# Last layer of a four-layer network: the threshold search takes two extra steps in rounds 7 and 13 and ends in round 16, and the kept tokens are chosen ahead of the last round's product

## The chip, the cores and the metric

The kernel runs on one core of one Trainium2 chip. The metric is the device time of one execution in microseconds, the median of several. The engines are named as in the profile: PE (matrix products), DVE (vector), ACT (activations), POOL (gathers and scatters), SP (issues the plain DMAs).

## The reference

Four layers work on 2 x 1024 tokens of 256 features; each adds the result of a conditioning part followed by a feed-forward part. Only the last feed-forward part matters here (16 experts):

```python
cap = math.ceil(CAP_FACTOR * bt / n)       # 1.25 * 2048 / 16 = 160
probs = softmax(einsum('btd,dn->btn', x, Wg))
top1_val, top1_idx = probs.max(-1), probs.argmax(-1)
masked = where(top1_idx == arange(n)[:, None], top1_val, -inf)
vals, idx = top_k(masked, cap)              # at most 160 tokens of each expert
xe = x_flat[idx]
out = gelu(xe @ W1 + b1) @ W2 + b2
y = x_flat.at[idx].set(out)                 # a token that is not kept stays x_flat
x = x + y
```

So each token goes to its best expert; an expert keeps the 160 tokens with the highest probability; a kept token gets the expert's output, a dropped one its own input again.

## The kernel before

The tokens lie in SBUF as 16 tiles of 128. For the last feed-forward part every token is computed, kept or not, and which are kept is found beside it.

**The products.** Tokens are gathered by expert into 20 rounds of 128 rows; a round has four lanes of 32 rows, and each lane has one expert. In round r PE does up(r), the first product (L2974, 16 matmuls), ACT applies the activation, PE turns the hidden tile (L2983, four transposes), DVE copies it from PSUM (L3098, tile hT, called hT(r) below), PE does down(r), the second product (L2999, 32 matmuls), ACT copies the result out (L3063), and POOL scatters it to a table in HBM (L2939). PE's order in round r is: bias of up(r), up(r), turn of hidden r-1, turn of the rows of r+1, bias of down(r-1), down(r-1). The weights of the four lanes are copied from a ring in SBUF to the lanes' own tiles, two quarters of up on DVE (L3105) and two on ACT (L3050); of the four of down DVE copies one in even rounds and two in odd ones (L3113), ACT the rest (L3058). The expert numbers of the round after next are read into registers (L2881).

**The search.** The smallest probability that an expert keeps is found bit by bit, 26 bits, for all 16 experts at once. A step n is a call of `try_bit`: DVE reads the sum of the last tally (L3126, L3128), tries the next bit (L3130), compares (L3131) and counts per partition (L3134); PE then sums over the partitions (L3005). The table `tally_at` says which sum is taken where: spot 0 of round r is inside up(r), spot 1 inside down(r-1). Even rounds have both, odd rounds spot 1 alone, so the 26 sums end with spot 0 of round 18. On DVE the step that reads spot 1's sum stands in the middle of round r, the one that reads spot 0's sum at the end of round r-1.

**The end.** `rank_even` (L3138 to L3142) marks the tokens above the threshold and those equal to it, `sum_surely` (L3009 to L3013, PE) counts them over the partitions, `choose_kept` (L3150 to L3156) makes one number per token, `keep`, and its complement `drop`. `add_dropped` (L3160) adds the input of the dropped tokens to the 16 tiles. When the last scatter has landed, SP loads the results back in four chunks of 512 KB (L1517), DVE adds them times `keep` (L3208, 16 instructions, four per chunk), and each chunk is stored to the output (L2914).

All queues are written out by hand: each engine runs its instructions in the order of its block, and waits on semaphores that the others raise.

Of the kernel before, what the change touches and what calls it, by code (L numbers as in the profile page):

```python
# [51 lines left out]
def build(nc, a, out):  # L52
    ctx = ExitStack()
    with ctx:
# [2756 lines left out]
        def half_ffn3():  # L2811


            E, NF, LANES, rounds = E3, 4, LANES0, ROUNDS3
            W, UP, DOWN, AHEAD = P // LANES, KD * FU, NF * D, 10
            tally_at, n = {}, 0
            for r in range(1, rounds):
                for spot in range(r % 2, 2):
                    if n <= TOP_BIT:
                        tally_at[r, spot] = n  # L2820
                        n += 1
            y = as_tokens(fc)
            with ExitStack() as own:
# [68 lines left out]
                with nc.Block() as block:  # L2892
# [51 lines left out]
                    def _(pe):  # L2944
# [33 lines left out]
                        def turn_hidden(r):  # L2978
                            pe.wait_ge(raw, r + 1)
                            if r >= 2:  # L2980
                                pe.wait_ge(hid_c, r - 1)
                            for f in range(NF):
                                last = pe.transpose(psum[:, 4 + r % 2, f * P:(f + 1) * P], h[:, r % 2, f * P:(f + 1) * P],  # L2983
                                                    ident[:])
                            last.then_inc(hid_t, 1)

                        def down_product(r):
                            if r >= 2:
                                pe.wait_ge(outc, r - 1)
                            add_bias(psum[:, 2 + r % 2, 0:D], r, FU, D)  # L2990
                            if (r + 1, 1) in tally_at:
                                sum_tally(tally_at[r + 1, 1])
                            pe.wait_ge(hid_c, r + 1)
                            pe.wait_ge(act_down, r + 1)
                            pe.wait_ge(dve_down, r + 1)
                            for f in range(NF):
                                for g in range(LANES):
                                    lo = f * P + g * W
                                    last = pe.matmul(psum[g * W:(g + 1) * W, 2 + r % 2, 0:D], hT[:, r % 2, lo:lo + W],  # L2999
                                                     own_down[:, g, f * D:(f + 1) * D], start=False, stop=(f == NF - 1))  # L3000
                            last.then_inc(down, 1)
# [5 lines left out]
                        def sum_surely():  # L3007
                            pe.wait_ge(certain, 1)
                            pe.matmul(psum[:, 7, 0:E], ones16[:], surely[:], start=True, stop=True).then_inc(sure, 1)  # L3009
                            pe.wait_ge(counted, 1)  # L3010
                            pe.matmul(psum[:, 7, E:E + E * NT], tri_less[:], even[:].rearrange("p e g -> p (e g)"),
                                      start=True, stop=False)
                            pe.matmul(psum[:, 7, E:E + E * NT], ones[:], cum[:].rearrange("p e g -> p (e g)"),  # L3013
                                      start=False, stop=True).then_inc(placed, 1)
# [9 lines left out]
                        for r in range(rounds):  # L3024
                            pe.wait_ge(chosen, 1 if r == 0 else 2)
                            up_product(r)
                            if r >= 1:
                                turn_hidden(r - 1)
                            if r + 1 < rounds:
                                turn_rows(r + 1)  # L3030
                            if r >= 1:
                                down_product(r - 1)
                        turn_hidden(rounds - 1)
                        down_product(rounds - 1)
                        sum_surely()

                    @block.scalar
                    def _(act):
# [52 lines left out]
                    def _(dve):  # L3091
                        link = chain(dve, order)

                        def turned_hidden(r):
                            dve.wait_ge(hid_t, r + 1)
                            if r >= 2:
                                dve.wait_ge(down, r - 1)
                            dve.tensor_copy(hT[:, r % 2, :], psum[:, 4 + r % 2, :]).then_inc(hid_c, 1)  # L3098
# [23 lines left out]
                        def try_bit(n):  # L3122

                            if n:
                                dve.wait_ge(summed, n)
                                link(dve.tensor_scalar(enough[:], psum[:, 7, 0:E], float(CAP), float(1 << (TOP_BIT + 1 - n)),  # L3126
                                                       ALU.is_ge, ALU.mult))
                                link(dve.tensor_tensor(cut[:], cut[:], enough[:], ALU.bitwise_or))  # L3128
                            if n <= TOP_BIT:
                                link(dve.tensor_scalar(cand[:], cut[:], 1 << (TOP_BIT - n), None, ALU.bitwise_or))  # L3130
                                link(dve.tensor_tensor(above[:], val[:], cand[:].bitcast(F32).unsqueeze(2).to_broadcast(  # L3131
                                    [P, E, NT]), ALU.is_ge))
                                with nc.allow_low_precision(reason="counts of at most 16 are exact"):
                                    dve.tensor_reduce(tally[:], above[:], AX_X, ALU.add).then_inc(tallied, 1)  # L3134

                        def rank_even():
                            limit = cut[:].bitcast(F32).unsqueeze(2).to_broadcast([P, E, NT])
                            dve.tensor_tensor(over[:], val[:], limit, ALU.is_gt)  # L3138
                            link(dve.tensor_tensor(even[:], val[:], limit, ALU.is_equal))
                            with nc.allow_low_precision(reason="counts of at most 16 are exact"):  # L3140
                                dve.tensor_reduce(surely[:], over[:], AX_X, ALU.add).then_inc(certain, 1)
                            dve.tensor_tensor_scan(cum[:].rearrange("p e g -> p (e g)"),  # L3142
                                                   runs0[:, 0:E, :].rearrange("p e g -> p (e g)"),
                                                   even[:].rearrange("p e g -> p (e g)"), 0.0, ALU.mult, ALU.add
                                                   ).then_inc(counted, 1)

                        def choose_kept():
                            dve.wait_ge(sure, 1)
                            dve.wait_ge(placed, 1)
                            link(dve.tensor_scalar(room[:], psum[:, 7, 0:E], -1.0, float(CAP), ALU.mult, ALU.add))  # L3150
                            link(dve.tensor_tensor(kept[:], psum[:, 7, E:E + E * NT].rearrange("p (e g) -> p e g", e=E),
                                                   room[:].unsqueeze(2).to_broadcast([P, E, NT]), ALU.is_lt))
                            link(dve.tensor_tensor(kept[:], kept[:], even[:], ALU.mult))
                            link(dve.tensor_tensor(kept[:], kept[:], over[:], ALU.add))
                            link(dve.tensor_reduce(keep[:], kept[:].rearrange("p e g -> p g e"), AX_X, ALU.add))
                            link(dve.tensor_scalar(drop[:], keep[:], -1.0, 1.0, ALU.mult, ALU.add))  # L3156
# [31 lines left out]
                        for r in range(rounds):  # L3188
                            if r >= 1:
                                turned_hidden(r - 1)  # L3190
                            if r + 1 < rounds:
                                fill_up(r + 1, experts[r + 1])
                            if (r, 1) in tally_at:
                                try_bit(tally_at[r, 1] + 1)
                            if r >= 1:
                                fill_down(r, experts[r])
                            if r + 2 < rounds:
                                experts.append(experts_of(dve, r + 2))
                            if (r + 1, 0) in tally_at:
                                try_bit(tally_at[r + 1, 0] + 1)  # L3200
                        turned_hidden(rounds - 1)
                        rank_even()
                        choose_kept()
                        add_dropped(0, NT)
                        for i in range(NT):
                            if i % TPC == 0:
# [6 lines left out]
        def layer3():  # L3213
            half_cond(3, wr3c, bias3, ("g3",), [(0, c) for c in range(NCH)], 3, a["l3c_routed"], 1.0 / 3.0, None)
            half_ffn3()
# [70 lines left out]
```

## Time and profile before

| what | value |
|---|---|
| median of 3 runs | 1571.78 us (1570.13 to 1575.46) |
| profiled execution | 1574.17 us, of which 1572.5 us are the profiled span |
| PE busy | 1367.5 us (87%) |
| DVE busy | 982.7 us (62%) |
| ACT busy | 732.2 us (47%) |
| POOL busy | 415.6 us (26%) |
| DMA | 202.40 MB, mean 129 GB/s |

Shares over the whole span say little of this change, since it touches the last 150 us alone. What counts there is the chain of waits (which piece of work released the next) and the timeline of PE and DVE.

### The profile page before, as it was taken

The page shows a single profiled execution, that of the slowest core. Times are in us where ns is not written, and L with a number is a line of the kernel's source. Part 1 is how long each engine was busy: PE and PEld are TensorE (multiplying, and loading weights), DVE is VectorE, ACT ScalarE, POOL GpSimd, SP SyncE. Part 2 cuts the span into 40 slices and gives each one's busy share as a digit, 9 for nine tenths or more (in the row PEclk, how much of TensorE's full clock was granted, in tenths as well). Part 3 has the DMA queues.
Part 4 walks back from the last instruction along what each step waited for, and adds up shares of the span by engine and source line. Part 5 has one row for each costly group of instructions (what it writes and reads, how often), then busy time and mean ns, then how long its engine had stood idle before and what let it go on. Part 6 is the DMA issues. An engine that isn't in the chain of part 4 may idle for free. (4 is left out here: it accounts for less than half of the span.)

```text
span 1572.5 us, 26959 instructions
## 1 busy us (share of the span) xinstructions
PE 1367.5 (87%) x8941; PEld 1033.9 (66%) x8941; DVE 982.7 (62%) x1712; ACT 732.2 (47%) x1066; POOL 415.6 (26%) x348
## 2 busy tenths in 40 slices
PE   7988879764798999798999999999897889956994
PEld 4753333532588988577888888888786679832442
DVE  5766767424754455655777777777465744367876
ACT  3366768212333333333655555555333223326993
POOL 0702222000262420020233333333100444404321
PEclk9999999855899999999999999999999999967997
DMA  4448983452322350150212220220131233353653
GB/s 165 139 161 325 368 326 112 174 181 94 134 88 94 132 185 1 54 227 1 94 37 98 108 107 28 108 107 22 49 113 51 107 117 130 112 181 122 201 173 121
DMA packets 84239, 202.40 MB, mean 129 GB/s; under 512 B 10721, under 2 KB 57698, under 8 KB 77954
## 3 DMA queue, kind: packets, MB, share of 16 engines
q1 hardware_dynamic: 69312, 160.21, 28.8%
q0 software_dynamic: 14784, 40.39, 7.5%
q8 instruction: 78, 1.28, 0.3%
q14 instruction: 63, 0.52, 0.1%
q10 hardware_dynamic: 2, 0.00, 0.0%
HBM read 157.58 MB, written 42.99 MB: 128 GB/s over the span
## 5 line engine op out<-in xcount | busy, mean ns | idle before, releaser
L661 POOL DMA_INDIRECT results<-sb_big,sb_s_out_row x63 | 133.2, 2115 | 457.0 <-ACT sb_big L887 293.2
L961 DVE TENSOR_TENSOR sb_h_split<-sb_big,sb_h_split 128x2048 fp32r<-128x2048 f32 x78 | 178.5, 2289 | 86.8 <-ACT sb_h_split L956 86.8
L956 ACT CAST sb_h_split<-sb_big 128x2048 fp32r x78 | 146.7, 1903 | 33.8 <-issue 32.4
L852 PE MATMUL ps<-sb_big,sb_e_hT 128*128 x624 | 141.0, 379 | 1.1 <-DVE sb_e_hT L1009 1.1
L1101 ACT COPY sb_g_space<-sb_big 128x1024 f32 x120 | 118.5, 1044 | 41.1 <-DMA sb_big<-in_l_routed 22.4
L324 PE MATMUL ps<-sb_h_split 128*128 128x512 f32 x312 | 133.5, 428 | 3.8 <-issue 2.8
L1101 DVE COPY sb_g_space<-sb_big 128x1024 f32 x168 | 108.1, 697 | 43.6 <-DMA sb_big<-in_l_routed 20.7
L852 PEld LDWEIGHTS ps<-sb_big,sb_e_hT 128*128 128x128 f32 x624 | 118.2, 190 | 18.5 <-issue 1.3
L326 PE MATMUL ps<-sb_h_split 128*128 128x512 f32 x312 | 123.8, 397 | 0.0
L1511 POOL DMA_INDIRECT sorted_in<-sb_big,sb_p_slots x64 | 70.1, 1096 | 202.2 <-DVE sb_p_slots L1330 167.2
L325 PE MATMUL ps<-sb_h_split 128*128 128x512 f32 x312 | 123.4, 395 | 0.0
L324 PE MATMUL ps<-sb_g_split,sb_g_ws 128*128 128x512 f32 x256 | 104.5, 408 | 12.8 <-DVE sb_g_product L524 8.4
L1141 PE MATMUL ps<-sb_g_space,sb_e_rT 128*32 128x512 f32 x768 | 94.6, 610 | 14.8 <-issue 7.5
L623 POOL DMA_INDIRECT results<-sb_big,sb_p_out_row x78 | 76.4, 980 | 113.2 <-DVE sb_big L765 112.6
L325 PE MATMUL ps<-sb_g_split,sb_g_ws 128*128 128x512 f32 x256 | 101.9, 398 | 0.0
L326 PE MATMUL ps<-sb_g_split,sb_g_ws 128*128 128x512 f32 x256 | 101.7, 397 | 0.0
L650 POOL DMA_INDIRECT sb_big<-by_token,sb_s_in_row x63 | 63.7, 1010 | 136.8 <-DVE sb_s_out_row L1381 112.6
L499 ACT ACTIVATE sb_g_sg<-ps 128x512 f32<-128x512 f32 x64 | 38.1, 597 | 121.5 <-PE ps L326 121.4
L706 PEld LDWEIGHTS ps<-sb_x_rT,sb_g_sg 128*128 128x128 f32 x624 | 84.8, 199 | 10.6 <-issue 6.6
L706 PE MATMUL ps<-sb_x_rT,sb_g_sg 128*128 128x128 f32 x624 | 86.0, 283 | 6.2 <-DVE sb_g_sg L759 6.2
L324 PE MATMUL ps<-sb_g_ws,sb_g_split 128*128 128x256 f32 x256 | 73.8, 288 | 10.0 <-DVE sb_p_out_row L1381 4.6
L524 DVE TENSOR_TENSOR sb_g_product<-sb_g_sg,ps 128x512 f32<-128x512 f32 x64 | 43.8, 685 | 61.6 <-ACT sb_g_sg L499 60.6
(468 smaller groups left out, 3064.7 us busy)
## 6 DMA issues: line engine op xcount, KB each, us to landing
sb_big<-in_l_routed SPq DMA_DIRECT2D x32, 1024.0 KB, 7.3
sb_big<-in_l2f_routed SPq DMA_DIRECT2D x8, 3072.0 KB, 11.5
sb_big<-in_l_routed SPq DMA_DIRECT2D x32, 512.0 KB, 7.8
sb_big<-results SPq DMA_DIRECT2D x32, 512.0 KB, 7.2
sb_big<-sorted_in SPq DMA_DIRECT2D x18, 512.0 KB, 5.0
sb_e_ring_up<-in_l_experts SPq DMA_DIRECT2D x16, 512.0 KB
sb_e_ring_down<-in_l_experts SPq DMA_DIRECT2D x16, 512.0 KB, 5.3
by_token<-sb_big SPq DMA_DIRECT2D x12, 512.0 KB, 4.2
```

Of the source, the lines that this page charges most:

```text
L324: pe.matmul(to, w[0], x[0], start=start, stop=False)
L325: pe.matmul(to, w[0], x[1], start=False, stop=False)
L326: return pe.matmul(to, w[1], x[0], start=False, stop=stop)
L623: pool.indirect_dma_start(out=results, out_offset=bass.IndirectOffsetOnAxis(ap=places.out_row[:, j:j + 1], axis=0), in_=self.tile(j), in_o ...
L661: pool.indirect_dma_start(out=results, out_offset=bass.IndirectOffsetOnAxis(ap=places.out_row[:, j:j + 1], axis=0), in_=self.tile(j), in_o ...
L706: last = pe.matmul(psum[:, j % 2, f * P:(f + 1) * P], self.own[:, j % 2, lo:lo + P], self.rT[:, j % 2, k * P:(k + 1) * P], start=(k == 0), ...
L852: last = pe.matmul(psum[:, 7, 0:D], self.hT[:, f // TPC, f % TPC * P:(f % TPC + 1) * P], self.weight(place, 2 * KD * self.F + f * D, D), s ...
L956: act.copy(self.own[part][:, 0, :], self.raw(e, part)).then_inc(self.own_high[part], 1)
L961: dve.tensor_tensor(self.own[part][:, 1, :], self.raw(e, part), self.own[part][:, 0, :], ALU.subtract).then_inc(self.own_low[part], 1)
L1101: last = copy(self.own[part][:, g, :], here.rearrange("p s n -> p (s n)"))
L1141: last = pe.matmul(psum[g * W:(g + 1) * W, 2 * part + u % 2, :], self.rT[:, r % 2, k, g * W:(g + 1) * W], self.own[part][:, g, lo:lo + FU] ...
L1511: pool.indirect_dma_start(out=table, out_offset=bass.IndirectOffsetOnAxis(ap=slots[:, n:n + 1], axis=0), in_=rows[:, n % NT, :], in_offset ...
```

## The change

Three things are changed, all in the last feed-forward part. The table `tally_at` gives rounds 7 and 13 a sum at spot 0 too, so that the 26 sums end with spot 1 of round 16. `rank_even` moves on DVE from behind the last hT copy to the end of round 18, and `choose_kept` to the place between DVE's last weight copies and the last hT copy. `sum_surely` moves on PE from the very end to the place behind down(18), ahead of the turn of hidden 19.

```diff
-                for spot in range(r % 2, 2):
+                for spot in range(0 if r in (7, 13) else r % 2, 2):
...
                             if r >= 1:
                                 down_product(r - 1)
+                            if r == rounds - 1:
+                                sum_surely()
                         turn_hidden(rounds - 1)
                         down_product(rounds - 1)
-                        sum_surely()
...
                                 try_bit(tally_at[r + 1, 0] + 1)
+                            if r == rounds - 2:
+                                rank_even()
+                        choose_kept()
                         turned_hidden(rounds - 1)
-                        rank_even()
-                        choose_kept()
                         add_dropped(0, NT)
```

The order of PE's instructions where the sums move (L3005 is the sum of a tally, L2960 the bias, L2974 up, L2999 down): first round 7, then rounds 17 and 18.

```order
 L2999 MATMUL ps<-sb_big,sb_e_hT 32x256 x16
 L2960 MATMUL ps<-sb_e_bias_parts,sb_e_which 128x512
+L3005 MATMUL ps<-sb_e_tally,sb_e_ones 128x16
 L2974 MATMUL ps<-sb_big,sb_e_rT 32x512 x8
 L2983 MATMUL ps<-sb_ident,sb_e_h 128x128 x4
```

```order
 L2960 MATMUL ps<-sb_e_bias_parts,sb_e_which 128x256
-L3005 MATMUL ps<-sb_e_tally,sb_e_ones 128x16
 L2999 MATMUL ps<-sb_big,sb_e_hT 32x256 x16
 L2960 MATMUL ps<-sb_e_bias_parts,sb_e_which 128x512
-L3005 MATMUL ps<-sb_e_tally,sb_e_ones 128x16
 L2974 MATMUL ps<-sb_big,sb_e_rT 32x512 x8
```

Up(7) (and up(13) in the same way) now stands behind a sum, down(16) and up(18) no longer do. PE at the end, behind down(18); L2983 is the turn of hidden 19, the last L2999 down(19):

```order
 L2999 MATMUL ps<-sb_big,sb_e_hT 32x256 x16
+L3009 MATMUL ps<-sb_e_surely,sb_e_ones 128x16
+L3011 MATMUL ps<-sb_e_even,sb_tri_less 128x256
+L3013 MATMUL ps<-sb_e_cum,sb_ones 128x256
 L2983 MATMUL ps<-sb_ident,sb_e_h 128x128 x4
 L2960 MATMUL ps<-sb_e_bias_parts,sb_e_which 128x256
 L2999 MATMUL ps<-sb_big,sb_e_hT 32x256 x16
-L3009 MATMUL ps<-sb_e_surely,sb_e_ones 128x16
-L3011 MATMUL ps<-sb_e_even,sb_tri_less 128x256
-L3013 MATMUL ps<-sb_e_cum,sb_ones 128x256
```

The three counts went ahead of the last turn and the last product. DVE at the end, in the kernel after, where each line number is one or two higher (L3099 is the hT copy, L3114 the copy of down's weights, L3161 `add_dropped`):

```order
L3143 SCALAR_TENSOR_TENSOR sb_e_cum<-sb_runs,sb_e_even 128x256
L3099 COPY sb_e_hT<-ps 128x512
L3114 REGISTER_ALU
L3114 COPY sb_big<-sb_e_ring_down 128x1024
L3114 REGISTER_ALU
L3114 COPY sb_big<-sb_e_ring_down 128x1024
L3151 TENSOR_SCALAR sb_e_room<-ps 128x16
L3152 TENSOR_TENSOR sb_e_kept<-ps,sb_e_room 128x256
L3154 TENSOR_TENSOR sb_e_kept<-sb_e_kept,sb_e_even 128x256
L3155 TENSOR_TENSOR sb_e_kept<-sb_e_kept,sb_e_over 128x256
L3156 TENSOR_REDUCE sb_e_keep<-sb_e_kept 128x16
L3157 TENSOR_SCALAR sb_e_drop<-sb_e_keep 128x16
L3099 COPY sb_e_hT<-ps 128x512
```

The end of `rank_even` now stands ahead of hT(18), and the whole of `choose_kept` ahead of hT(19), which before followed the weight copies at once.

## Rows read from the trace of the kernel before

**Rows 1.** Chain of waits, last 44 us: start us, us, what it was.
```profile
1529.40 0.42 PE ps L2960
...
1549.07 1.93 PE ps L2999 x32
...
1551.65 0.45 PE ps L3013 x2
...
1552.19 0.19 DVE sb_e_room L3150
```

**Rows 2.** Timeline, last round: start us, us, engine line operation [idle before].
```profile
1544.71 1.93 PE L2999 MATMUL ps<-sb_big,sb_e_hT 128*32 128x256 f32 x32 [0.47 <-DVE sb_e_hT L3098]
...
1546.80 1.30 DVE L3113 COPY sb_big<-sb_e_ring_down 128x1024 f32 x2 [2.14 <-PE ps L2999]
...
1547.16 0.38 PE L2960 MATMUL ps<-sb_e_bias_parts,sb_e_which 48*128 48x256 f32 x1
...
1548.01 0.68 DVE L3098 COPY sb_e_hT<-ps 128x512 f32<-128x512 f32 x1
...
1549.73 0.68 DVE L3142 TENSOR_TENSOR_SCAN sb_e_cum<-sb_runs,sb_e_even 128x256 f32<-128x256 f32 x1
...
1554.60 6.42 DVE L3160 SCALAR_TENSOR_TENSOR sb_big<-sb_big,sb_e_drop 128x256 f32<-128x256 f32 x16
1561.06 6.42 DVE L3208 SCALAR_TENSOR_TENSOR sb_big<-sb_big,sb_e_keep 128x256 f32<-128x256 f32 x16
```

**Rows 3.** One line's view, the first load of the results, 1554 to 1554.6.
```profile
L1517 SPq DMA_DIRECT2D sb_big<-results x1: 378/378/378, 1554.3 to 1554.3; - x1
...
DMA to landing us min/median/max: 3.9/3.9/3.9
```

**Rows 4.** Stretches: length, PE, PEld, DVE, ACT, POOL busy, PEclk, DMA share, GB/s.
```profile
1555.00:1562.00 7.00, 0.00 (x0) 0.00 (x0) 6.96 (x19) 0.00 (x0) 0.00 (x0) 0.50 0.93 299
1563.50:1570.00 6.50, 0.00 (x0) 0.00 (x0) 3.98 (x11) 0.00 (x0) 0.00 (x0) 0.50 0.98 322
...
1554.50:1555.00 0.50, 0.00 (x0) 0.00 (x0) 0.46 (x2) 0.00 (x0) 0.00 (x0) 0.50 0.00 0
1433.00:1436.00 3.00, 2.80 (x16) 0.68 (x16) 0.06 (x1) 2.99 (x5) 2.17 (x3) 0.50 0.68 165
```

**Rows 5.** Timeline, DVE, around the seventh and eighth round of the experts.
```profile
1471.04 0.42 DVE L3134 TENSOR_REDUCE sb_e_tally<-sb_e_above 128x16 bf16<-128x256 f32 x1
1471.46 0.69 DVE L3113 COPY sb_big<-sb_e_ring_down 128x1024 f32 x1
1473.73 0.69 DVE L3098 COPY sb_e_hT<-ps 128x512 f32<-128x512 f32 x1 [1.58 <-PE ps L2983]
...
1478.45 0.18 DVE L3126 TENSOR_SCALAR sb_e_enough<-ps 128x16 int32<-128x16 f32 x1 [0.21 <-issue]
...
1479.87 0.68 DVE L3098 COPY sb_e_hT<-ps 128x512 f32<-128x512 f32 x1
```

**Rows 6.** Timeline, PE, the same stretch.
```profile
1471.18 1.92 PE L2974 MATMUL ps<-sb_big,sb_e_rT 128*32 128x512 f32 x16
...
1477.20 1.93 PE L2974 MATMUL ps<-sb_big,sb_e_rT 128*32 128x512 f32 x16
```

**Rows 7.** One line's view, DVE's register operations, 1470.9 to 1474.
```profile
L2881 DVEq FUSED_REGOPS  x4: 183/186/190, 1471.9 to 1472.7; - x4
```

**Rows 8.** Timeline, PE, round 18.
```profile
1534.91 0.49 PE L2960 MATMUL ps<-sb_e_bias_parts,sb_e_which 48*128 48x512 f32 x1
...
1535.78 1.92 PE L2974 MATMUL ps<-sb_big,sb_e_rT 128*32 128x512 f32 x16
```

**Rows 9.** Timeline, DVE, rounds 18 and 19.
```profile
1541.54 0.69 DVE L3113 COPY sb_big<-sb_e_ring_down 128x1024 f32 x1 [1.26 <-PE ps L2999]
1543.96 0.69 DVE L3098 COPY sb_e_hT<-ps 128x512 f32<-128x512 f32 x1 [1.73 <-PE ps L2983]
```

**Rows 10.** Timeline, PE, the first round.
```profile
1433.20 3.64 PE L2974 MATMUL ps<-sb_big,sb_e_rT 128*32 128x512 f32 x16 [3.34 <-DVE sb_big L3105]
```

## The prediction

> **What bounds the kernel now.** I read the chain of waits over the last 44 us first, then the timeline of the same stretch, then the landings and the DMA rate. The chain [rows 1] goes through PE in the rounds (the bias and up of round 17 begin at 1529.40), through down(19) at 1549.07, on to the counts of `sum_surely` (the last, L3013, is done at 1552.10) and then to DVE alone: `choose_kept` begins at 1552.19, `add_dropped` at 1554.60, the mixing at 1561.06, and it ends at 1567.48 [rows 1, 2]. So behind the last round DVE is what the end waits for, not the transfers: the first chunk of results is issued at 1554.3 and lands 3.9 us later, at 1558.2 [rows 3], and DVE comes to it only at 1561.06 [rows 2], 2.86 us late. The loads are done by 1562.0, the stores run from 1563.5 to 1570.0, each 7 and 6.5 us long with the DMA engines 0.93 and 0.98 busy [rows 4]. The reader should see that a DVE that is free earlier can win 2.86 us at most before it stands before the landing, and that the transfers behind that are nearly full.
>
> In the rounds, two facts matter. An odd round such as round 7 has no sum ahead of up, which begins at 1471.18; an even one has it, and up(8) begins at 1477.20, 0.16 us after the end of a tally [rows 5, 6]. And in an even round DVE is idle for 1.58 us before the hT copy [rows 5], while in the odd one the copy at 1479.87 follows a search step without a gap.
>
> **Edit 1, extra sums in rounds 7 and 13.** PE must wait in up(7) for a tally that ends at 1471.04 + 0.42 = 1471.46 [rows 5]; with the same 0.16 us up(7) begins at 1471.62 in place of 1471.18 [rows 6], 0.44 later. DVE gets a step at the end of round 6. It stands behind the register operations of the next expert numbers, the last of which starts at 1472.7 and takes 0.18 and a little [rows 7], so it begins at about 1472.97; in the odd round a step's beginning (1478.45) and the following copy (1479.87) are 1.42 us apart [rows 5]. So hT(6) begins at 1472.97 + 1.42 = 1474.39 in place of 1473.73 [rows 5]: 0.66 late. That is more than the 0.44 of PE, so it decides. Behind it the next DVE work (copies, step, next tally) is what up(8) waits for, without slack, so it is kept: 2 x 0.66 = +1.32. Bounds: if something later had slack, nothing; if the whole step of about 1.5 us (1478.45 to the tally's end) came on top, 2 x 1.5 = +3.0. I take 1.32, since each of its pieces is a row.
>
> **Edit 2, no sums in rounds 17 and 18.** Up(18) begins at 1535.78, its bias at 1534.91 [rows 8]; in round 17, without a sum, the bias takes 0.42 in the chain [rows 1], so up(18) could begin at 1535.33: -0.45. The sum that leaves down(16) was not what it waited for: 0. A bound below is -0.45 - 0.18 (one such PE sum), above 0.
>
> **Edit 3, `rank_even` at the end of round 18.** DVE's copy there ends at 1541.54 + 0.69 = 1542.23 and hT(18) begins at 1543.96 [rows 9], a hole of 1.73 us. `rank_even` takes from the end of hT(19), 1548.69, to 1550.41 [rows 2]: 1.72 us. It just fits: 0, at most +0.3 for its waits on itself. What hides it is the wait for PE's turn of hidden 18; had that come earlier the 1.7 us would be on the path.
>
> **Edit 4, `sum_surely` and `choose_kept` ahead of the last round's product.** Measure from the start of down(18), 1544.71 [rows 2]. Down(19) to the visible counts is 1552.19 - 1549.07 = 3.12 us [rows 1]; DVE's weight copies end at 1548.10 [rows 2], 3.39 behind down(18), so PE's part is covered and `choose_kept` begins at about +3.41. It takes 1554.60 - 1552.19 = 2.41 us [rows 1, 2]. Then comes hT(19) at +5.82; from an hT copy to the product is 0.75 (1543.96 to 1544.71) [rows 2, 9], so down(19) begins at +6.57. Before, it began 1549.07 - 1544.71 = 4.36 behind. This edit delays the last product by 2.21 us. The copy hT(19) is queued behind `choose_kept`, and down(19), its result, its scatter and all four loads wait for that copy. The slack that hT(19) had, 1549.07 - 1548.01 - 0.75 = 0.31, is in this already. Bounds: 2.41 - 0.31 = 2.1, if `choose_kept` follows the weight copies without any seam, and 2.6, if PE's counts come 0.4 later than the weight copies end.
>
> So down(19) begins 1.32 - 0.45 + 2.21 = 3.08 us later.
>
> **A clock that may fall.** PE now idles ahead of down(19): the bias (0.38 at 1547.16) ends at 1547.54 [rows 2]. With the counts ahead of it and the shift it would end near 1549.6 and the product begin at 1552.1, some 2.5 us idle. In round 0 PE was idle 3.34 us ahead of the 16 matmuls of an up product, and these took 3.64 us at a granted clock of 0.50, the level of 1.2 GHz, against 1.92 at full [rows 4, 6, 10]. At the end the last matmul is done at 1552.10 and the clock is 0.50 from 1554.5 on [rows 1, 4]. The new idle time lies at this edge. Down(19) takes 1.93 us [rows 1]; at half clock 1.93 more. I take half of it, +0.9, with 0 and +1.9 as bounds.
>
> **The tail.** `add_dropped`, 6.42 us, now runs from the hT copy, 0.7 us ahead of down(19), and ends about 5.7 behind its start, while the first chunk lands 1558.2 - 1549.07 = 9.1 behind: hidden. Mixing starts at the landing, which is -2.86 against the old chain. But the stores then come earlier than the loads are done. In the old run loads ended at 1562.0 and stores took 6.5 us [rows 4]; back to back they end at 1568.5 instead of 1570.0: -1.5. Which of the two holds depends on whether stores run beside loads. I take -1.8, near the second, since the DMA engines are 0.93 to 0.98 busy in both stretches. The Trainium skill, "DMA: Bandwidth & Descriptors", section "Queues, rings and completion order", says that on each DMA engine the descriptors of a ring are consumed in ring order; loads and stores are both issued from SP, so by it the first store goes behind the fourth load, which speaks against the change's full gain. By that rule this term is -1.5, without it -2.86. The old trace has no load beside a store and does not show it.
>
> **Sum.** 3.08 + 0.9 - 1.8 = +2.2 us. The profiled execution would go from 1574.17 to about 1576.4; it lies 2.4 us above the median of 1571.78, and the same difference on the median gives 1574.0. What this kernel's measurement can tell from no change is 0.3%, 4.7 us, so the forecast is "no change that can be measured", slightly on the slow side.
>
> **Rivals.**
>
> *A. The hidden work wins.* The extra steps of rounds 7 and 13 fall into the 1.58 us holes [rows 5] without delaying anything, the clock holds, and stores run beside loads: -0.45 + 2.21 - 2.86 = -1.1, giving 1570.7. For it speaks the hole in the even rounds; against it the register operations that end at 1472.9 [rows 7], which leave only 0.8 us of the hole.
>
> *B. Slower: the last product at half clock.* Place: down(19). Price: all of its 1.93 us, with the stores strictly behind the loads: 3.08 + 1.93 - 1.5 = +3.5, giving 1575.2. It decides once the wait for hT(19) is long enough for the clock to fall before the product starts; 2.5 us of idle against 3.34 where it was seen before a product [rows 10]. If the search steps also cost their full 1.5 each, the sum is 3.5 + 3.0 - 1.32 = +5.2 and 1577.0, the only way past 0.3%.
>
> *C. The choice costs nothing.* `choose_kept` is hidden beside the last round after all, because hT(19) is late for another reason (ACT's weight copies). Then the 2.21 goes and the sum is 1.32 - 0.45 - 1.8 = -0.9, giving 1570.9. Against it: hT(19) began at 1548.01 and down(19) at 1549.07 [rows 1, 2], with the 0.31 us of slack worked out above, not 2.4.
>
> **Chances.** Forecast (between +1 and +3): 0.50. A: 0.15. B: 0.20 (0.04 of it with full-price steps). C: 0.10. The rest, 0.05, is what moves with another build. Faster by over 0.3%: 0.04; within 0.3%: 0.88; slower by over 0.3%: 0.08. The three runs shown spread by 5.3 us, so medians move by more than a microsecond by themselves. The range is 1570.5 (rival A) to 1577.0 (B with full steps).
>
> **What would show it.** In the changed profile: up(7) and up(13) wait for a tally, and hT(6) and hT(12) come 0.66 us later against the rounds before; up(18) follows its bias at once; no idle of DVE between `rank_even` and hT(18); PE idle about 2.5 us ahead of down(19), with down(19) at 1.9 us if the clock held and up to 3.9 if not; `add_dropped` over before the first chunk lands; no gap in the DMA rate between loads and stores. The prediction is wrong if the rounds 7 and 13 take as long as the other odd rounds, if down(19) starts less than 5 us behind down(18), or if the tail from the last scatter to the last store shrinks by more than 3 us.

## The result, and the profile after

| | before | after |
|---|---|---|
| median | 1573.09 us (20 runs, 1569.53 to 1576.95) | 1575.97 us (20 runs, 1573.27 to 1580.28) |
| ratio | | 1.0020, 95% interval 1.0011 to 1.0029 |
| profiled execution | 1574.17 us, span 1572.5 | 1580.28 us, span 1578.5 |

The change makes the kernel about 3 us slower. That is clear of noise over 20 runs and below the 0.3% at which the forecast drew its line. The profiled execution of after is the slowest of its runs; part of the 6.0 us by which its span is longer is not from the change, as the table below shows.

The timeline of the last round of after (start us, us, engine, line, operation; here line numbers of DVE and ACT are one or two higher than before, so L3099 is the hT copy, L3161 `add_dropped`, L3210 the mixing):

```profile
1547.41 1.93 PE L2999 MATMUL ps<-sb_big,sb_e_hT 128*32 128x256 f32 x32 [0.47 <-DVE sb_e_hT L3099]
...
1550.71 0.17 DVE L3151 TENSOR_SCALAR sb_e_room<-ps 128x16 f32<-128x16 f32 x1
...
1553.11 0.69 DVE L3099 COPY sb_e_hT<-ps 128x512 f32<-128x512 f32 x1
1553.72 6.41 DVE L3161 SCALAR_TENSOR_TENSOR sb_big<-sb_big,sb_e_drop 128x256 f32<-128x256 f32 x16
...
1553.86 3.64 PE L2999 MATMUL ps<-sb_big,sb_e_hT 128*32 128x256 f32 x32 [2.68 <-DVE sb_e_hT L3099]
...
1558.21 2.77 POOL L2939 DMA_INDIRECT results<-sb_big,sb_s_out_row  x1 [7.17 <-ACT sb_big L3064]
1562.43 2.03 SPq L1517 DMA_DIRECT2D sb_big<-results  x4
1566.46 6.64 DVE L3210 SCALAR_TENSOR_TENSOR sb_big<-sb_big,sb_e_keep 128x256 f32<-128x256 f32 x16 [6.33 <-DMA sb_big<-results]
```

The reader compares with [rows 2]. Down(18), 1547.41, and down(19), 1553.86, are 6.45 us apart against 4.36. The hT copy stands behind `choose_kept`, which begins at 1550.71. Down(19) takes 3.64 us against 1.93. The last scatter takes 2.77 us. In the kernel before it took 0.97:

```profile
1551.71 0.97 POOL L2939 DMA_INDIRECT results<-sb_big,sb_s_out_row  x1 [3.37 <-ACT sb_big L3063]
```

DVE then idles until the first load lands and mixes from 1566.46 on.

The chain of waits of the kernel after (start us, us, what): the bias and up(18) first, and at the end two transfers in the place where DVE's `add_dropped` stood before.

```profile
1538.18 0.42 PE ps L2960
1538.60 1.85 PE ps L2974 x16
...
1558.21 4.21 DMA results<-sb_big,sb_s_out_row
...
1563.40 6.41 DMA sb_big<-results
```

Up(18) follows its bias, and the end now waits for the scatter (4.21 us from its start to its landing) and for the loads.

PE around round 7 of after; L3005 is the sum of a tally:

```profile
1467.16 1.92 PE L2974 MATMUL ps<-sb_big,sb_e_rT 128*32 128x512 f32 x16
...
1473.36 0.18 PE L3005 MATMUL ps<-sb_e_tally,sb_e_ones 128*128 128x16 bf16 x1 [0.26 <-DVE sb_e_tally L3135]
1473.47 1.92 PE L2974 MATMUL ps<-sb_big,sb_e_rT 128*32 128x512 f32 x16
...
1479.73 0.64 PE L2974 MATMUL ps<-sb_big,sb_e_rT 128*32 128x512 f32 x4
```

From up(6) to up(8) is 1479.73 - 1467.16 = 12.57 us; before, it was 11.89 (1465.31 to 1477.20, the latter in [rows 6]).

The transfers of after: stretches with length, busy times of PE, PEld, DVE, ACT, POOL, the granted clock, the DMA share and GB/s; then the landings of the four stores.

```profile
1563.30:1575.60 12.30, 0.00 (x0) 0.00 (x0) 6.51 (x16) 0.00 (x0) 0.00 (x0) 0.50 1.02 339
```

```profile
DMA to landing us min/median/max: 3.4/3.9/4.4
```

Loads and stores now form one stretch of 12.3 us without a gap, the DMA engines full. In [rows 4] they were two stretches with a gap of 1.5 us. A store takes up to 4.4 us from its issue to its landing; in the kernel before all four took about 3.0. The last load is issued at 1564.0 and lands 7.2 us later, at 1571.2; the first store, issued at 1568.16, lands 4.4 later, at about 1572.6, behind it.

Where the span's 6.0 us come from, step by step, each a difference of the same distance in the two traces:

| distance | before | after | difference |
|---|---|---|---|
| span's start to up(2) | 1441.41 | 1443.25 | +1.84 |
| up(2) to down(18) | 103.30 | 104.16 | +0.86 |
| down(18) to down(19), starts | 4.36 | 6.45 | +2.09 |
| down(19) to the last scatter's start | 2.64 | 4.35 | +1.71 |
| scatter's start to the first load's issue | 2.59 | 4.22 | +1.63 |
| first load's issue to the mixing | 6.76 | 4.03 | -2.73 |
| mixing's start to the span's end | 11.44 | 12.04 | +0.60 |

The first line lies ahead of everything that was changed: it is how two executions differ (the kernel before alone spread over 7 us in these runs). The others sum to +4.2. The runs' medians say +2.9, with an interval from +1.7 to +4.6, which holds both.

### The profile page after: what moved, and what is told of

Read it like the earlier page. It is cut to its first block and busy times, and to the rows that moved or that the text cites. A ratio compares the mean times of both kernels' runs of the same rounds, so it can differ in the third digit from the quotient of the medians.

```text
span 1578.5 us, 26960 instructions
## 1 busy us (share of the span) xinstructions
PE 1371.0 (87%) x8941; PEld 1035.6 (66%) x8941; DVE 982.7 (62%) x1712; ACT 732.9 (46%) x1066; POOL 416.6 (26%) x348
## 3 DMA queue, kind: packets, MB, share of 16 engines
q8 instruction: 78, 1.28, 0.3%
## 5 line engine op out<-in xcount | busy, mean ns | idle before, releaser
L324 PE MATMUL ps<-sb_g_split,sb_g_ws 128*128 128x512 f32 x256 | 104.1, 406 | 12.3 <-DVE sb_g_product L524 8.0
```

What stands on the lines that cost most here:

```text
L324: pe.matmul(to, w[0], x[0], start=start, stop=False)
```

## The experiments

The rows under each are from the timeline of that kernel (start us, us, engine, line, operation, in brackets the idle time before it and what ended it); the line numbers differ by one to three from kernel to kernel, and the tile names tell which step it is: `sb_e_hT` feeds down, `sb_e_drop` is `add_dropped`, `sb_e_keep` the mixing, `results<-sb_big` the scatter, `sb_big<-results` the loads. Where no median is given, the kernel was executed once.

**1. The table of sums.** Two kernels: the kernel before with the new table alone, and the kernel after with the old table.

```diff
-                for spot in range(r % 2, 2):
+                for spot in range(0 if r in (7, 13) else r % 2, 2):
```

> The kernel before with the new table of sums alone. From up(6) to up(8) and from up(12) to up(14) 12.55 us each in place of 11.9, from up(17) to up(18) 5.6 in place of 6.0; so the last rounds come 0.87 us later counted from up(2). Rival: 0.

Measured, PE in the kernel before with the new table: up(6) and the beginning of up(8).

```profile
1462.05 1.92 PE L2974 MATMUL ps<-sb_big,sb_e_rT 128*32 128x512 f32 x16
...
1474.61 0.64 PE L2974 MATMUL ps<-sb_big,sb_e_rT 128*32 128x512 f32 x4
```

From up(6) to up(8) it is 12.56 us. Up(12) to up(14) are 1498.03 and 1510.41, 12.38 us, against 11.72 in the kernel before; up(17) to up(18) are 1527.82 and 1533.41, 5.59 us against 6.03 (1529.75 to 1535.78). From up(2) to down(18): 1438.12 to 1542.28, 104.16 us, just as in the kernel after, against 103.30. So the whole of the +0.86 is the table's.

> The kernel after with the old table of sums: no extra sums in rounds 7 and 13, the search ends in round 18 again; rank_even, sum_surely and choose_kept stay where the change put them. If each extra sum costs 0.66 us and the two that left gave back 0.45, from up(6) to up(8) is 11.9 us as before (12.57 in the kernel after), down(18) begins 0.87 us earlier counted from up(2), and the median falls by about 0.9 us against the kernel after, less than the runs can tell. Rival: the extra steps are free and the early end of the search is what makes room for rank_even; then hT(18) comes later and the last rounds get longer by more than 0.5 us.

Measured, the kernel after with the old table, its last round:

```profile
1542.00 1.93 PE L2999 MATMUL ps<-sb_big,sb_e_hT 128*32 128x256 f32 x32 [0.47 <-DVE sb_e_hT L3099]
...
1548.31 6.41 DVE L3161 SCALAR_TENSOR_TENSOR sb_big<-sb_big,sb_e_drop 128x256 f32<-128x256 f32 x16
...
1548.44 3.54 PE L2999 MATMUL ps<-sb_big,sb_e_hT 128*32 128x256 f32 x32 [2.68 <-DVE sb_e_hT L3099]
...
1552.71 2.85 POOL L2939 DMA_INDIRECT results<-sb_big,sb_s_out_row  x1 [7.09 <-ACT sb_big L3064]
```

Up(6) and up(8) lie at 1462.59 and 1474.49, 11.90 us apart. From up(2), 1438.69, to down(18), 1542.00, it is 103.31 us: the 0.86 is gone, although `rank_even` still stands at the end of round 18. The search need not end early for the rest of the change; the table bought nothing. The median, 1575.61 us against 1571.82 for the kernel before (ratio 1.0028, interval 1.0012 to 1.0044), doesn't show 0.9 us, as expected. The scatter is slow here too, 2.85 us.

**2. Is it DVE that holds the last scatter?** `add_dropped` waits until POOL has written the descriptors.

```diff
                                 in_=rows[:, r, :], in_offset=None).then_inc(stored, 16)
+                        pool.memset(signal[:], 0.0).then_inc(issued, 1)
...
+                        dve.wait_ge(issued, 1)
                         add_dropped(0, NT)
```

> The kernel after with one wait more: DVE starts add_dropped only when POOL has finished writing the last scatter's descriptors (a memset of one column behind it raises the semaphore). Theory 1, DVE's instructions with two inputs in SBUF keep POOL out: the last scatter takes 1.0 us in place of 2.77 and lands 2.6 us after its start in place of 4.21; the mixing starts about 0.8 us earlier, bound by add_dropped itself. Theory 2, the scatter is slow because POOL was idle for 7 us or PE's clock is low: it stays at 2.8 us and lands after 4.2, and the hold makes the end later by some 5 us.

The end of the kernel with the hold:

```profile
1554.96 0.97 POOL L2940 DMA_INDIRECT results<-sb_big,sb_s_out_row  x1 [7.18 <-ACT sb_big L3066]
...
1556.11 6.42 DVE L3163 SCALAR_TENSOR_TENSOR sb_big<-sb_big,sb_e_drop 128x256 f32<-128x256 f32 x16 [5.56 <-POOL sb_e_signal L2943]
1557.39 2.03 SPq L1517 DMA_DIRECT2D sb_big<-results  x4
1562.56 6.42 DVE L3213 SCALAR_TENSOR_TENSOR sb_big<-sb_big,sb_e_keep 128x256 f32<-128x256 f32 x16
```

The scatter takes 0.97 us and the loads are issued 2.43 us behind its start. Theory 2 falls: POOL was idle for 7.18 us before this scatter as well, and down(19) ran at the low clock (3.64 us). It is slow only when DVE works beside it. The mixing starts 6.45 us behind `add_dropped`, bound by it. Median 1573.86, ratio 1.0013 (0.9999 to 1.0027).

**3. The clock, and a fixed or an open-ended hold.** PE is kept busy ahead of down(19).

```diff
                         turn_hidden(rounds - 1)
+                        for _n in range(12):
+                            pe.matmul(psum[:, 6, 384:512], ident[:], tri_less[:], start=True, stop=True)
                         down_product(rounds - 1)
```

> The kernel after with 12 more matmuls on PE (into a bank that nothing reads) between the turn of hidden 19 and down(19), so that PE is not idle there. Clock theory: down(19) takes 1.93 us in place of 3.64 and starts as late as before, 6.45 us behind down(18). The last scatter then comes 1.7 us earlier into add_dropped, some 2.7 us behind its start. If DVE keeps POOL out until it is done, the scatter lasts about 4.5 us (3.7 until add_dropped ends and 0.85), lands at the same time as in the kernel after, and the 1.7 us are given back: same median as after. If the delay of the scatter is a fixed 1.8 us, it takes 2.8 us again and the kernel is 1.7 us faster than the one after.

The last round with PE kept busy (the first row is the added work):

```profile
1547.82 2.84 PE L3037 MATMUL ps<-sb_tri_less,sb_ident 128*128 128x128 f32 x24
...
1550.86 6.41 DVE L3163 SCALAR_TENSOR_TENSOR sb_big<-sb_big,sb_e_drop 128x256 f32<-128x256 f32 x16
...
1550.99 1.93 PE L2999 MATMUL ps<-sb_big,sb_e_hT 128*32 128x256 f32 x32
...
1553.64 4.47 POOL L2939 DMA_INDIRECT results<-sb_big,sb_s_out_row  x1 [5.48 <-ACT sb_big L3066]
```

Down(19) takes 1.93 us at a granted clock of 1.00; in the kernel after the 3.64 us had 0.50, so they were the clock. But nothing is won: the scatter starts 2.78 us behind `add_dropped` and lasts 4.47, to 1558.11, which is 0.84 behind the end of `add_dropped` (1550.86 + 6.41 = 1557.27). In the kernel after it ended 0.85 behind it (1558.21 + 2.77 against 1553.72 + 6.41), in the one with the old table 0.84. The hold is not a fixed time; it lasts until DVE's row of instructions is over. From down(18), 1544.53, to the end of the span, 1575.8, it is 31.27 us, against 31.09 in the kernel after (1547.41 to 1578.5): whether the clock falls ahead of down(19) made no difference to the end here, where the scatter is held. Median 1577.53, ratio 1.0034 (1.0018 to 1.0049): no faster than after.

**4. When does it hold?** First, `add_dropped` starts just ahead of the scatter.

```diff
+                        dve.wait_ge(outc, rounds)
                         add_dropped(0, NT)
```

> The kernel after, with add_dropped held only until ACT has copied out the last result, so that it starts about 0.2 us before the scatter, with POOL idle for 7 us as before. If what matters is that DVE is in the middle of a long row of such instructions, the scatter gets through near its start, as it did with the copy first: 1.0 us, landing 2.5. If POOL's long idle time is what makes it weak against a busy DVE: 6.5 us or more, until add_dropped is done.

The last round with `add_dropped` started late:

```profile
1549.39 1.93 PE L2999 MATMUL ps<-sb_big,sb_e_hT 128*32 128x256 f32 x32 [2.68 <-DVE sb_e_hT L3099]
...
1551.80 6.42 DVE L3161 SCALAR_TENSOR_TENSOR sb_big<-sb_big,sb_e_drop 128x256 f32<-128x256 f32 x16 [2.46 <-ACT sb_big L3064]
1552.04 1.09 POOL L2939 DMA_INDIRECT results<-sb_big,sb_s_out_row  x1 [5.46 <-ACT sb_big L3064]
```

1.09 us, with DVE busy all the while. So DVE's work beside the scatter does not by itself hold it for the whole row. (The clock did not fall here: down(19) takes 1.93 us after the same 2.68 us of idle time.)

Then POOL is given something to do shortly before.

```diff
+                            if r == rounds - 1:
+                                pool.wait_ge(down, rounds)
+                                pool.memset(signal[:], 0.0)
                             pool.wait_ge(outc, r + 1)
```

> The kernel after with one small memset on POOL when down(19) is done, so that POOL has just worked when the last scatter comes. If the long idle time makes the scatter slow, it takes about 1 us now. If the row of DVE instructions does, the memset or the scatter is held until add_dropped ends, as before (2.8 us).

The same with the memset on POOL:

```profile
1546.94 6.41 DVE L3165 SCALAR_TENSOR_TENSOR sb_big<-sb_big,sb_e_drop 128x256 f32<-128x256 f32 x16
...
1550.81 0.10 POOL L2941 MEMSET sb_e_signal<- 128x1 f32 x1 [6.56 <-PE ps L3003]
1551.43 2.76 POOL L2943 DMA_INDIRECT results<-sb_big,sb_s_out_row  x1 [0.52 <-ACT sb_big L3068]
```

The memset takes 0.10 us in the midst of `add_dropped`, the scatter behind it 2.76, to 0.84 behind DVE's end (1546.94 + 6.41). So idle time is not the cause, and an instruction of POOL that only writes SBUF gets through where the scatter, which reads its row numbers from there, doesn't.

**5. The copy first.** Old table; the turn and the copy of hidden 19 go ahead, `sum_surely` stands between that turn and down(19), `choose_kept` behind the copy. The edit is shown against the kernel after, with the table left out.

```diff
-                            if r == rounds - 1:
-                                sum_surely()
                         turn_hidden(rounds - 1)
+                        sum_surely()
                         down_product(rounds - 1)
...
-                        choose_kept()
                         turned_hidden(rounds - 1)
+                        choose_kept()
                         add_dropped(0, NT)
```

> Old table; the turn of hidden 19 and the copy hT(19) go first, then sum_surely (ahead of down(19) on PE) and choose_kept (behind the copy on DVE). Down(19) should begin 4.4 us behind down(18) as in the kernel before, at full clock, 1.9 us long: the 2.1 us and the 1.7 us of the clock go. add_dropped then runs from about 2.1 us behind the start of down(19) to 8.5 us behind it, over the last scatter. Theory 1 (DVE keeps POOL out): the scatter takes 6 to 7 us and lands after 8 us, and the kernel gains nothing, about 1573 to 1576. Theory 2: the scatter takes 1.0 us and the kernel is 2 to 3 us faster than before, about 1571.

The last round with the copy first:

```profile
1545.44 1.93 PE L2999 MATMUL ps<-sb_big,sb_e_hT 128*32 128x256 f32 x32 [0.55 <-DVE sb_e_hT L3098]
...
1547.40 6.42 DVE L3160 SCALAR_TENSOR_TENSOR sb_big<-sb_big,sb_e_drop 128x256 f32<-128x256 f32 x16
...
1548.08 1.04 POOL L2939 DMA_INDIRECT results<-sb_big,sb_s_out_row  x1 [3.37 <-ACT sb_big L3063]
...
1554.69 6.42 DVE L3209 SCALAR_TENSOR_TENSOR sb_big<-sb_big,sb_e_keep 128x256 f32<-128x256 f32 x16 [0.87 <-DMA sb_big<-results]
```

Down(19) starts 4.36 us behind down(18) (1541.08), at full clock. The scatter takes 1.04 us though it starts 0.68 us into `add_dropped`; my theory 1 said 6 to 7. DVE is ready 0.87 us before the first load lands. From down(19) to the span's end it is 21.06 us; in the kernel before 1572.5 - 1549.07 = 23.43. Medians 1568.15 against 1571.82, ratio 0.9987 (0.9970 to 1.0004).

> As the one with the copy first, and add_dropped held until the last scatter's descriptors are written. Theory 1: scatter 1.0 us, landing 2.6, add_dropped from 3.7 us behind the start of down(19) to 10.1, mixing 0.9 us behind the first landing, no gap between loads and stores: 1.5 to 2 us faster than the kernel before, about 1571.3. Theory 2: the hold only costs, the same as copy first without it or up to 1 us slower.

The last round with the copy first and the hold:

```profile
1545.57 1.93 PE L3001 MATMUL ps<-sb_big,sb_e_hT 128*32 128x256 f32 x32 [0.56 <-DVE sb_e_hT L3100]
...
1548.21 0.97 POOL L2940 DMA_INDIRECT results<-sb_big,sb_s_out_row  x1 [3.38 <-ACT sb_big L3065]
...
1549.43 6.42 DVE L3162 SCALAR_TENSOR_TENSOR sb_big<-sb_big,sb_e_drop 128x256 f32<-128x256 f32 x16 [1.96 <-POOL sb_e_signal L2943]
...
1555.89 6.42 DVE L3212 SCALAR_TENSOR_TENSOR sb_big<-sb_big,sb_e_keep 128x256 f32<-128x256 f32 x16
```

The scatter was not in need of the hold: `add_dropped` starts 2 us later, the mixing 10.32 us behind down(19) in place of 9.25. From down(19) to the end it is 21.73 us. Median 1570.04, ratio 0.9993 (0.9977 to 1.0008).

**6. The point in `add_dropped`.** The copy-first kernel with one and with two more copies of ACT (of data that nothing reads) ahead of the last result.

```diff
+                        act.wait_ge(down, rounds)
+                        for g in range(2, 3):            # range(2, 4) in the second
+                            act.copy(own_up[:, g, :], ring_up[:, g, :])
                         result(rounds - 1)
```

> As the one with the copy first, but ACT makes one copy of about 1 us more (of data that nothing reads) before it copies out the last result, so that the last scatter starts some 1.7 us behind the start of add_dropped in place of 0.68. If DVE keeps POOL out at every point of add_dropped but its first instructions, the scatter takes 6.42 - 1.7 + 0.85 = 5.6 us; if only later, 1.0 us as at 0.68.

One copy more on ACT:

```profile
1550.88 6.42 DVE L3163 SCALAR_TENSOR_TENSOR sb_big<-sb_big,sb_e_drop 128x256 f32<-128x256 f32 x16
...
1552.51 1.28 POOL L2939 DMA_INDIRECT results<-sb_big,sb_s_out_row  x1 [4.32 <-ACT sb_big L3063]
```

> The same with two copies of ACT: the scatter starts some 2.7 us behind the start of add_dropped, with the order of the copy-first kernel. It should be held to the end of add_dropped as in the kernel with PE kept busy: 6.42 - 2.7 + 0.85 = 4.6 us, landing 1.3 to 1.6 us behind its end. If what made the scatter fast was this order and not the point in add_dropped, it takes 1.0 us.

Two copies more on ACT:

```profile
1550.38 6.42 DVE L3163 SCALAR_TENSOR_TENSOR sb_big<-sb_big,sb_e_drop 128x256 f32<-128x256 f32 x16
...
1552.96 1.12 POOL L2939 DMA_INDIRECT results<-sb_big,sb_s_out_row  x1 [5.26 <-ACT sb_big L3063]
```

1.28 and 1.12 us, at 1.63 and 2.58 us into `add_dropped`, where 4.6 was expected for the second. The kernel with PE kept busy was held at 2.78 us, so the point in the row is not it either. What the held kernels (after, old table, PE busy, POOL awake) have in common is that `add_dropped` follows the hT copy on DVE with no wait between; in the free ones there is a wait ahead of its first instruction (in the copy-first kernels for the last result of `choose_kept`).

Even the free scatters are not quite free. The instructions of `add_dropped` are 0.48 us long and start 0.40 us apart. In experiment 4 the first of them, begun at 1551.80, is over at 1552.28, and the scatter that started beside it ends at 1553.13, 0.85 behind; in all the free kernels the scatter ends 0.84 to 0.85 us behind the end of the one instruction that was under way when it started. So in the held kernels the scatter waits for the row, in the free ones for one instruction.

**7. A wait and nothing else.**

```diff
                         turned_hidden(rounds - 1)
+                        dve.wait_ge(hid_c, rounds)
                         add_dropped(0, NT)
```

> The kernel after with DVE waiting for its own copy hT(19) to be done before add_dropped starts; nothing else. In the runs so far the scatter was held to the end of add_dropped wherever add_dropped followed that copy without a wait (the kernel after, the old table, PE kept busy, POOL awake), and took 1.0 to 1.3 us wherever a wait stood ahead of it (copy first, with one and two late copies of ACT, held until the result). If that is the cause: the scatter, again 4.4 us (or 2.7 us where the clock holds) behind the start of add_dropped, takes about 1.0 us and lands after 2.5, and the mixing starts at the landing or 1.5 us earlier than in the kernel after. If it is something else, as that down(19) is late, the scatter takes 2.8 us (4.5 where the clock holds).

The end of the kernel with that one wait more:

```profile
1549.42 0.69 DVE L3099 COPY sb_e_hT<-ps 128x512 f32<-128x512 f32 x1
1550.15 6.42 DVE L3161 SCALAR_TENSOR_TENSOR sb_big<-sb_big,sb_e_drop 128x256 f32<-128x256 f32 x16
...
1550.17 1.93 PE L2999 MATMUL ps<-sb_big,sb_e_hT 128*32 128x256 f32 x32 [2.69 <-DVE sb_e_hT L3099]
...
1552.81 1.04 POOL L2939 DMA_INDIRECT results<-sb_big,sb_s_out_row  x1 [5.48 <-ACT sb_big L3064]
1555.31 2.03 SPq L1517 DMA_DIRECT2D sb_big<-results  x4
```

DVE waits for its own copy, 0.04 us between its end and the start of `add_dropped` (in the kernel after the two overlap by 0.08). The scatter starts 2.66 us into it, almost where it was held for 4.47, and takes 1.04; the loads are issued 2.50 us behind it. Nothing else was changed, so in this profiled execution the wait decides; the clock did not fall here, but neither did it in the kernel with PE kept busy, where the scatter was held. The kernel's median is 1575.39, ratio 1.0017 (1.0004 to 1.0031): the late down(19) is still in it, and what the wait alone is worth over many runs is not shown.

**8. The copy-first kernel again.**

> The copy-first kernel once more, to settle its time: 21.1 us from the start of down(19) to the end of the span against 23.4 in the kernel before, the rounds unchanged, so 2.4 us faster than before, ratio 0.9985; the scatter takes 1.04 us again if it starts 0.7 us behind the start of add_dropped. If it does not, it is a matter of luck and the median lies above that of the kernel before.

From down(19), 1548.32, to the end, 1569.6, it is 21.28 us, and the scatter again takes 1.04, 0.69 us into `add_dropped`. Medians 1571.00 against 1573.26, ratio 0.9986 (0.9972 to 1.0000). Two separate comparisons gave 0.9987 and 0.9986, each with an interval that reaches 1, which agrees with the 2.2 to 2.4 us (0.14 to 0.15%) that the traces show from down(19) to the end. So against the kernel after it is the faster one; that it also beats the kernel before is shown by the traces and not by the runs alone.

## Why the prediction was right, and where a step was not

It said 1574.0 us, 2.2 above the kernel before; measured were 1575.97 and +2.9. Edit by edit:

- **Edits 1 and 2**, +1.32 - 0.45 = +0.87. Measured +0.86, and the kernel with the table alone gives the same 0.86. For round 7 the forecast was 0.66 and the trace has 12.57 - 11.89 = 0.68; for up(18) it was -0.45, and the trace has 5.59 - 6.03 = -0.44. Rival A, the extra steps hidden in DVE's holes, is out.
- **Edit 3**, `rank_even` in the hole, 0. Right: with the old table up(2) to down(18) takes 103.31 us against 103.30.
- **Edit 4**, the last product +2.21 late. Measured +2.09. `choose_kept` began 3.30 us behind down(18) in place of 3.41, and the rest followed. That this order, not the choice itself, is the price is shown by the copy-first kernel, where the distance is 4.36 again. Rival C is out.
- **The clock**, +0.9 between 0 and +1.9. It fell in some executions and not in others: down(19) takes 3.54 to 3.64 us in four of the six profiled kernels that leave PE idle for about 2.68 us ahead of it, and 1.93 in two. So the fall, Rival B's mechanism, is real, and lengthens down(19) by 1.7 us. But the working put it on the path, and in the kernel after it was not: with the clock held, in the kernel with PE kept busy, the scatter starts earlier and is held longer, and the end comes no sooner (31.27 us against 31.09).
- **The tail**, -1.8. This step failed. Its parts that were priced came out: the first landing in place of `add_dropped` gave 2.73 of the 2.86, and from the mixing's start to the end, where the stores now stand behind the loads, 0.60 came back, so -2.1, in the range of -1.5 to -2.86. What the working left out is that `add_dropped` would run beside the last scatter. It was put down as hidden for nothing; it held the scatter for 1.63 us. Measured is -0.5 in place of -1.8.

Clock and tail together were put at -0.9, and the trace has 1.71 + 1.63 - 2.73 + 0.60 = +1.2. These two are one price: the scatter ends behind `add_dropped` at either clock, and a slower down(19) only makes the hold shorter. The whole sum of the trace is +4.2 where +2.2 was forecast. That the median came out at +2.9, near the forecast, is in part luck: the 2.1 us by which this step was off were covered by nothing but the width of the range.

The row that could have warned stood in the trace of before. The scatter of round 5 starts just behind the weight copy of [rows 5] that runs from 1471.46 to 1472.15:

```profile
1471.54 1.47 POOL L2939 DMA_INDIRECT results<-sb_big,sb_s_out_row  x1 [3.66 <-ACT sb_big L3063]
```

It ends at 1473.01, 0.86 us behind the end of that copy. Of the 20 scatters 19 start beside a weight copy of DVE, and 18 of these end 0.84 to 0.88 us behind the end of the copy and take up to 1.48 us; the first of all starts within 0.01 us of its copy and takes 1.00. The last starts with no DVE work beside it and takes 0.97. So the trace of before already showed that DVE's work holds a scatter, though only for one instruction.

The Trainium skill, "SBUF — State Buffer", section "SBUF: two separate sides", says that DVE and GpSimd share one pair of SBUF ports as an exclusive lock, held for the whole instruction, and that a DVE instruction with two SBUF inputs keeps out a GpSimd operation that reads SBUF. The traces agree where a wait stands ahead of `add_dropped`: in six profiled executions the scatter took 1.04 to 1.28 us and ended 0.84 to 0.85 behind the one instruction under way. They agree too in that a memset, which reads nothing, was not held. They differ from "for the whole instruction" where no wait stands there: in four kernels the same instructions kept the scatter out for all that was left of the row, in the kernel with PE kept busy for 3.6 us or some nine instructions, until 0.84 to 0.85 us behind the last.

Why a copy without a wait behind it makes a hold of the whole row out of a hold of one instruction stays open, be it that it reads PSUM or something else. That the copy overlaps the next instruction by 0.08 us is not enough as a reason, since the instructions inside the row overlap by as much in the free kernels too.

The prediction also weighed the rule of the Trainium skill, "DMA: Bandwidth & Descriptors", section "Queues, rings and completion order", that the descriptors of a ring are consumed in order. In the kernel after the stores, issued from 1568.16 on, landed 3.4 to 4.4 us later, the first of them behind the last load, with the engines full and no gap, which agrees with it.

## What to carry to other kernels

Work moved off the end of an engine's queue is hidden only if nothing that the end waits for is queued behind it: put the copy that feeds the last product first and the bookkeeping behind it, as in experiment 5. And when long vector work is moved beside an indirect DMA, look at that DMA's own duration in the trace; if it has grown to the end of the vector work, a wait ahead of the first vector instruction (0.1 us) may free it. Compare it also with the end of the single vector instruction under way at its start, since even a short hold shows there.

## What the runs showed of the hardware

- A scatter issued on GpSimd beside 16 back-to-back DVE instructions with two SBUF inputs took 2.76 to 4.47 us in four kernels in which these followed a DVE copy without a wait, and ended 0.84 to 0.85 us after the last of them. With a semaphore wait ahead of the first it took 1.04 to 1.28 us in six profiled executions of five kernels, and ended 0.84 to 0.85 us after the one under way at its start. Alone it took 0.97.
- Beside a weight copy of DVE (f32, 128x1024, SBUF to SBUF) 18 scatters of the kernel before ended 0.84 to 0.88 us after the end of that copy.
- After about 2.68 us of idle time the 32 matmuls of a product took 3.54 to 3.64 us in four profiled kernels (granted clock 0.50 to 0.53) and 1.93 in two (1.00): after the same idle time the clock fell in some executions and held in others.
- Loads and stores together, back to back, kept the DMA engines full for 12.3 us; a store issued while loads were under way took up to 1.4 us longer to land.
